# Output projection of an attention stage: the next chunk's normalisation is woven into the projection loop

## What was changed

Stage A is called for chunk 0 only. For every other chunk its two loads are issued in stage B of the chunk before, behind the load of the residual. Its eight broadcasts and eight multiplies are put one by one behind the eight projection groups. The projection's wait for a free PSUM buffer also changes: where a group waited for the newest VectorE event, it now waits for the residual add that last read its own buffer.

```diff
@@ stageB(ch)
+                nb = (ch + 1) % 2
+                pre = ch + 1 < 8
                 self.w(Q, sv, ep_prev[0])
                 e_x = self.load_chunk_f32(xf, self.scr2, c0)
+                if pre:
+                    ncols = slice(c0 + 512, c0 + 1024)
+                    self.w(Q, st, proj_done[nb])
+                    self.lq_on(self.sh[nb],
+                               ybT[nb][:, :].rearrange("p (t s) -> p t s", s=512),
+                               self.yscr[:, ncols].rearrange("(t p) s -> p t s", p=128))
+                    self.lq_on(self.sh[nb],
+                               drecb[nb][:, :].rearrange("p (t s) -> p t s", s=512),
+                               self.drec[:, ncols].rearrange("(t two) s -> two t s",
+                                                             two=2))
                 self.w(T, sv, ybn_evt[b])
                 for ot in range(NT):
                     pb_ = ot % 2
-                    self.w(T, sv, sv.n if ot > 1 else 0)
+                    self.w(T, sv, pr_free[pb_])
                     for kt in range(NT):
                         ...
                     e_o = st.inc(ins)
+                    if pre:
+                        self.w(T, sv, bcast_free[pb_])
+                        if ot == 0:
+                            self.w(T, self.sh[nb], self.sh[nb].n)
+                        e_bc = st.inc(T.matmul(pbc[pb_][:, :], sel2[:, :],
+                                               drecb[nb][:, ot * 512:ot * 512 + 512],
+                                               start=True, stop=True))
                     ...
-                    sv.inc(V.tensor_tensor(x3f[:, osl], pr[pb_][:, :], xf[:, osl], ALU.add))
+                    pr_free[pb_] = sv.inc(V.tensor_tensor(x3f[:, osl], pr[pb_][:, :],
+                                                          xf[:, osl], ALU.add))
+                    if pre:
+                        self.w(V, st, e_bc)
+                        bcast_free[pb_] = sv.inc(V.tensor_tensor(
+                            ybT[nb][:, ot * 512:ot * 512 + 512],
+                            ybT[nb][:, ot * 512:ot * 512 + 512],
+                            pbc[pb_][:, :], ALU.mult))
+                if pre:
+                    ybn_evt[nb] = sv.n
                 proj_done[b] = st.n
                 ...
             stageA(0)
             for ch in range(8):
-                if ch + 1 < 8:
-                    stageA(ch + 1)
                 stageB(ch)
```

More of the change, by code:

```diff
@@ L949, in attn_b @@
             ybn_evt = [0, 0]
+            pr_free = [0, 0]
             ep_prev = [0]
```

## What the kernel has to compute

```python
x = x + attn_a(layernorm(x))      # linear attention
x = x + ffn(layernorm(x))
x = x + attn_b(layernorm(x))      # softmax attention, 16 heads of 64
x = x + ffn(layernorm(x))
...
# the end of attn_b, where the change acts
attn = jax.nn.softmax(scores, axis=-1)
y = jnp.einsum('bhqk,bhkd->bhqd', attn, v)
y = y.transpose(0, 2, 1, 3).reshape(Bsz, Sq, Dm)
return y @ Wproj
```

## Where the time went without the edit

| | us |
|---|---|
| median of two runs | 6575.05 (6480.54 to 6669.56) |
| the profiled execution | 6274.36 |
| its span, slowest core | 6273.1 |
| TensorE busy in the span | 4761.9 |
| VectorE busy in the span | 1498.7 |
| `pr` matmuls start, first to last | 4723.8 to 5131.4 |

### One profiled run, no edit

The page is one execution under the profiler, slowest core; times in us unless marked ns, Lnnn a source line. Parts: engine busy times, 40 slices in busy tenths (PEclk is TensorE's granted clock), DMA queues, the critical chain, the costliest instruction groups (busy, mean ns, idle before and its releaser), DMA issues.

```text
span 6273.1 us, 56079 instructions; the slowest of 8 cores (6221.0 to 6273.1 us)
## 1 busy us (share of the span) xinstructions
PE 4761.9 (76%) x19408; PEld 1763.4 (28%) x19408; DVE 1498.7 (24%) x2096; ACT 1827.6 (29%) x2414; POOL 81.7 (1%) x158
## 2 busy tenths in 40 slices
PE   3599676675997877666888888888875547997877
PEld 0133222222443333222222222222221113443333
DVE  5444355540000222213211221222004440000000
ACT  1101001012331000000676776777770003330000
POOL 0000000000001000000000000000000000001000
PEclk6699888887998888888787888888887778998988
DMA  3200211114225333210000000000002223226333
GB/s 93 42 1 1 54 40 54 42 42 100 76 76 134 96 107 104 85 25 1 6 6 5 6 6 6 5 6 7 6 18 95 101 87 97 75 75 157 108 108 121
DMA packets 259266, 356.23 MB, mean 57 GB/s; under 512 B 20341, under 2 KB 168053, under 8 KB 256694
## 3 DMA queue, kind: packets, MB, share of 16 engines
q1 hardware_dynamic: 237462, 304.53, 15.0%
q0 software_dynamic: 21536, 48.12, 4.6%
HBM read 257.96 MB, written 142.74 MB: 64 GB/s over the span
## 4 chain that ended last, share of the span: by engine, by line
PE 64%; DVE 11%; ACT 11%; DMA 7%; issue 4%; DVEq 1%; ACTq 1%; POOL 1%; SPq 0%; another core or an unknown queue 0%; POOLq 0%
PE f2pyo L580 7%; ACT expb L895 6%; PE f1pph L533 6%; PE f1pyo L580 6%; PE f2pph L533 6%; PE py L859 4%; PE psc L876 4%; PE py L863 3%; DVE xnt L235 2%; PE pr L991 2%; PE ppt L485 2%; PE ppk L313 2%; PE ppb L467 2%; PE p L679 2%; PE ppv L321 2%
## 5 line engine op out<-in xcount | busy, mean ns | idle before, releaser
L895 ACT ACTIVATE expb<-psc 128x1024 bf16<-128x1024 f32 x896 | 897.6, 1023 | 294.5 <-PE psc L883 280.1
L859 PE MATMUL py<-expb,vpair 128*65 128x512 bf16 (+3 forms) x1152 | 471.5, 409 | 246.1 <-ACT expb L895 209.6
L580 PE MATMUL f2pyo<-f2hb,f2w 128*128 128x512 bf16 x2048 | 462.6, 390 | 134.3 <-DMA f2hb<-scr_h 115.9
L580 PE MATMUL f1pyo<-f1hb,f1w 128*128 128x512 bf16 x2048 | 475.1, 396 | 51.0 <-DVE xnt L235 24.5
L533 PE MATMUL f2pph<-xnt,f2w 128*128 128x512 bf16 x2048 | 449.6, 381 | 63.8 <-DMA f2w<-w 57.7
L533 PE MATMUL f1pph<-xnt,f1w 128*128 128x512 bf16 x2048 | 448.9, 381 | 63.7 <-DMA f1w<-w 61.4
L876 PE MATMUL psc<-xnt,kpair 64*128 64x512 bf16 (+3 forms) x1152 | 473.6, 411 | 2.7 <-issue 1.4
L883 PE MATMUL psc<-xnt,kpair 64*128 64x512 bf16 (+3 forms) x1152 | 472.4, 410 | 0.0
L863 PE MATMUL py<-expb,vpair 128*65 128x512 bf16 (+3 forms) x1152 | 469.1, 407 | 0.0
L835 DVE CAST ybuf<-py 64x512 bf16<-64x512 f32 x64 | 43.7, 683 | 1176.8 <-PE py L863 1139.6
L580 PEld LDWEIGHTS f2pyo<-f2hb,f2w 128*128 128x128 bf16 x2048 | 204.2, 100 | 392.8 <-issue 164.6
(11 more groups left out here) (198 smaller groups left out, 4673.8 us busy)
## 6 DMA issues: line engine op xcount, KB each, us to landing
p_xf<-xT SPq DMA_DIRECT2D x16, 2048.0 KB, 10.0
scr_h<-f1hs SPq DMA_DIRECT2D x256, 128.0 KB
f1hb<-scr_h SPq DMA_DIRECT2D x64, 512.0 KB, 11.1
scr_h<-f2hs SPq DMA_DIRECT2D x256, 128.0 KB
f2hb<-scr_h SPq DMA_DIRECT2D x64, 512.0 KB, 9.0
scr<-p_x1f SPq DMA_DIRECT2D x8, 2048.0 KB, 6.9
f1xf<-scr SPq DMA_DIRECT2D x8, 2048.0 KB, 16.7
scr<-f1x2f SPq DMA_DIRECT2D x8, 2048.0 KB, 8.1
```

The source lines that it names most:

```text
L580: ins = T.matmul(pyo[ot][:, :], w2s[jt][:, ot * 128:ot * 128 + 128], hb[gi][:, jj * 512:jj * 512 + 512], start=(jt == 0), stop=(jt == NJ - 1))
L859: T.matmul(py0[0:65, pcol0:512], vpair[p % 2][:, pt * 130:pt * 130 + 65], expb[pbank][:, pcol0:512], start=(pt == 0), stop=(pt == plast))
L895: exp_free[bank] = ss.inc(Sc.activation(expb[bank][:, :], psc[bank][:, :], AF.Exp, scale=0.125))
```

## Forecast, written ahead of the run

Nothing saturated; a chain of handovers between TensorE and VectorE sets the pace. About 12.5 us saved in each of six chunks, 10 in the last and 6 in the first make about 90 us: 6482 us, range 6400 to 6540.

## Measured

The kernel now needs 1.2% less time.

The changed kernel has a median of 6416.66 us over 11 runs (6185.91 to 6671.86), the kernel before 6578.3 us over 10 (6264.14 to 6698.49). The ratio is 0.9876, with a 95% interval of 0.9848 to 0.9905: about 1.2% faster. The medians, here and in the experiments, include runs in which the cores of one die were clocked lower; the ratios and the numbers read from traces leave those out. The lowest times, 6264.14 and 6185.91 us, are 78 us apart, which fits the ratio, and the 162 us between the medians are not the effect of the change alone. Against the 6575.05 us of the first two runs, 6482 us had been predicted, a ratio of 0.986.

What follows compares the result with a forecast made beforehand.

Steps and rivals of the forecast that it cites:

- the narrowed wait: Projection groups: no longer waiting for the last group's add and handovers, removing 1.08 us idle from each 2.97 us group.
- The steady group: Projection loop: TensorE sets about 2.15 us per group, 1.89 of matmuls plus about 0.24 of broadcast; VectorE needs 1.38.
- Groups 0 and 1 in the window: End of each normalisation: idle TensorE can do the next projection's first two groups while VectorE finishes.
- The chunk's sum: After the normalisation: 15.4 us in place of 30.1, plus 2 for the clock; about 12.5 saved in six chunks.
- The normalisation: Normalisation over the width in each chunk: stays as it was, 26.3 us.
- The clock: After the normalisation: TensorE's clock is at half and recovers some microseconds after work resumes; 2 us added a chunk.
- The loads: Next chunk's loads, now behind the residual's: should have landed by the idle window, as no DMA moves then.
- the strongest way to no gain: Group 0's broadcast waits for loads, later groups queue, half clock lasts through the loop: about 6590 us; no separate chance.
- First and last chunk: Projection part's ends: 10 us saved in the last, which had no broadcasts; 6 in the first, where weights still arrive.

## Review

### Why the prediction was right

**The main cause.** The gain comes from the narrowed wait. Before, every projection group from the third on waited for VectorE's newest event, which was the add of the group just before it, although it wrote the other PSUM buffer: two buffers were there and only one was in use at a time. With that one wait changed and nothing else, the projection part, which is the eight chunks together, fell from 463.4 to 402.0 us (medians of the eight cores); with the whole change it falls to 386.3 us. So 61 of 77 us come with the wait alone. The reverse run agrees: with the multiplies woven in and the old wait kept, the part took 460.1 us, 3 us less than before. The prediction named this wait first.

**The steady group: right, by two errors that cancel.** The prediction put a group (eight matmuls and one woven broadcast) at 2.15 us, 1.89 of matmuls and about 0.24 of broadcast. Start to start it is 2.15 us. But eight matmuls alone follow each other every 1.73 us once nothing stops them (1.89 includes the tail of the last one), and a broadcast among them costs about 0.42 us, not 0.24.

**Groups 0 and 1 in the window: right.** The window is the last 10 us of a chunk's normalisation over the width, in which VectorE works alone and TensorE stood idle before. The prediction let the next chunk's first two groups run there. They did, and the 12.2 us saved in each of six middle chunks stand against 12.5 forecast. What the prediction did not see is that this window and the woven multiplies are worth something only together. With the wait narrowed and the window closed (group 0 made to wait for the last normalised tile), a chunk took 47.6 us; with the window open but the multiplies in a row, 47.8; with neither, 48.0; with both, 44.1. The rows show why. Weaving alone removes a stage of 5.1 us, but adds 2.9 us of broadcasts to TensorE's path, a last multiply of 0.6 us and a handover of 0.25 us, and its first groups lose 0.7 us more to the half clock (2.2 us, not 1.5). The window alone removes two groups of 5.3 us, but puts 1.4 us of adds ahead of the multiplies, and the next two groups take 3.0 us more, 2.6 of it because the clock is at half again. With both, the two groups that leave are worth more (6.5 us with their broadcasts), the pause behind them is 4.25 us, and the clock costs 1.6 us. From the last normalised tile to the next chunk's square that makes 16.8 us, where closing the window gives 21.0; 6.5, less 0.9 of add and handover, less 1.6, plus 0.25 of handover, is the 4.2 between them.

**The chunk's sum: right, again with errors that cancel.** Behind the normalisation the prediction counted 0.85 us for an add and its handover, 12.9 for six groups, 1.6 for the last add and multiply and 2 for the clock, 17.4 in all. In the chunk shown they took 0.93, 12.9, 1.4 and 1.6, which is 16.8; the six middle chunks have a mean of 17.0. The normalisation was to stay at 26.3 us and took 27.1 as a mean, so that 44.1 us came out beside 43.7 by the sum. The 26.3 us had been read from one chunk: in the kernel before, the slowest core had 26.2 to 26.4 us in three middle chunks and 27.2 to 27.5 in the other three. The forecast of 6482 us is 93 us under 6575.05, where its terms add up to 91.

**The clock: right in size.** The prediction added 2 us a chunk. In the changed kernel the first two groups after the pause took 3.29 and 2.59 us where 2.15 is the steady value, 1.6 us together. Windows of one microsecond (PEclk is the third number from the end) show when; the last row is of the kernel before, in a stretch of groups with pauses of 1.08 us between them:

```profile
4900.00:4901.00 1.00, 0.27 (x2) 0.18 (x3) 1.00 (x2) 0.00 (x0) 0.00 (x0) 1.00 0.00 0
4902.00:4903.00 1.00, 1.00 (x4) 0.30 (x2) 0.37 (x1) 0.00 (x0) 0.00 (x0) 0.50 0.00 0
4905.00:4906.00 1.00, 1.00 (x7) 0.39 (x4) 0.08 (x1) 0.00 (x0) 0.00 (x0) 1.00 0.06 16
...
4901.00:4906.00 5.00, 3.77 (x16) 1.42 (x16) 0.69 (x1) 0.00 (x0) 0.00 (x0) 1.00 0.00 0
```

The pause of 4.25 us in the changed kernel ended at 4900.73 with the clock still at 1.00. It fell about a microsecond later, when TensorE was already at work again, and was back at 1.00 by 4905. With the old wait and the woven multiplies the pause was 6.08 us, the clock fell before it ended, and the next group ran wholly at half clock. The Trainium skill, "TensorE: Matmul & The Clock Gate", section "HAM oscillation — how this bites in real kernels", describes a kernel whose waits between bursts of matmuls let the clock drop, so that every burst starts at the low one. The traces agree with that for the 6.08 us (3.57 us for the next group in place of 1.89); after 4.25 us the burst began at the full clock and lost it on the way.

**The loads: the outcome right, the reason not quite.** They now stand behind the residual's load, and the strongest way to no gain that the prediction named was that TensorE would be held up by them; its 6590 us had no sum behind it. The prediction took them to have landed because no DMA moved any longer in the idle window. In the changed kernel DMA still ran at a share of 0.94 when group 0 had begun (4890 to 4891) and at 0.03 from 4892 on, and group 0's broadcast came at 4893.34: one to two microseconds of margin, and group 0 ran at half clock ahead of it. On the slowest core that was enough in the middle chunks (0.3 us of waiting in all, over six chunks). In the first chunk that broadcast waited 2.65 us there, and 2.1 to 4.0 us on the eight cores.

**First and last chunk: both over-sized.** The last chunk was credited with 10 us, and gave 5.3: before the change too it had no broadcasts, and so already ran groups 0 and 1 in the window. Only the wait was left to gain (6.1 us behind the normalisation), and the normalisation before it took 0.8 us more. The first chunk was credited with 6 us, and gave 3.7 us on the slowest cores: projection weights still arrived between matmuls, and the next chunk's loads held up the first woven broadcast. With the wait alone that chunk took 47.4 us in the median, with the whole change 52.2. Those two terms are most of the distance between the 90 us forecast and the 82.2 us by which the span fell.

### What to carry to other kernels

A buffer pair works as a pair only if the producer waits for the event that freed its own buffer. A wait for "the newest event of that engine" makes one buffer of two, and gets worse with each instruction that is later put behind the consumer: here a projection group's 2.97 us became 3.56 when the multiplies were woven in under the old wait, and 1.73 when the wait was narrowed and nothing else changed. So look at the idle time before each matmul group and who ends it, and mend that wait before moving any work; then try reorderings in pairs, since here two of them (the woven multiplies, and groups 0 and 1 under the normalisation) gave under half a microsecond a middle chunk alone and 3.9 together, and over the whole part either alone lost 3 us.

### What the runs showed of the hardware

A pause of TensorE cost more than its length. With 6.08 us of idle time before a group (the old wait, with the multiplies woven in), the granted clock read 0.63 over the 5 us around the group's start and then 0.50, and two groups in a row took 3.57 us in place of 1.89, the second of them after a pause of only 1.14 us. With 4.25 us (the changed kernel) the clock fell about a microsecond after the pause had ended, and the next two groups lost 1.6 us. With pauses of 1.08 us before each group of 1.89 us (the kernel before) the clock stayed at 1.00.

A broadcast matmul with only two rows of weights costs as much as two full ones when it stands between projection groups: 0.42 us, against 1.73 us for eight matmuls with 128 rows. It reads the same 512 columns; why it costs twice 0.216 us is not shown by these runs.

The normalisation, whose code did not change, took 26.2 to 27.5 us in different chunks, in the kernel before as well, and more often the longer time where the window was used: as means of the six middle chunks, 26.3 to 26.8 us before by core, 26.4 with the wait alone, 26.7 with the wait and the weave but no window, and 27.0 or 27.1 in the three kernels with the window. Most of it lies in the statistics matmuls, which took 4.2 us in the short cases and up to 5.2 in the long ones. In one of the long ones, in the changed kernel, the 5 us around their start read a granted clock of 0.62, where a short one of the kernel before read 0.82. Why the clock falls earlier there in some chunks stays open.
